# Unread TensorE products at the end of a feed-forward, in the attention's first half-steps and in its last group

### What is the reference?

```python
x = x + 0.5 * _L0_ffn_ref(_layernorm(x), router_w, router_b, w1, b1, w2, b2)
x = x + _L0_attn_ref(_layernorm(x), wq, wk, wv, wo_w, wo_b)
x = x + 0.5 * _L0_ffn_ref(_layernorm(x), router_w, router_b, w1, b1, w2, b2)

# _L0_attn_ref, 16 heads of 8 features
scores = jnp.einsum('bhqd,bhkd->bhqk', Q, K) / math.sqrt(DIM_K)
weights = jax.nn.softmax(scores, axis=-1)
out = jnp.einsum('bhqk,bhkd->bhqd', weights, V)

# _L0_ffn_ref, for each of the 16 experts
hmid = jax.nn.gelu(x @ w1e + b1e, approximate=False)
acc = acc + (hmid @ w2e + b2e) * ce[:, None]
```

### Which lines change?

Nothing that is read is computed in another way. What is added are products of 128 rows by 512 columns whose results nobody reads: three after the last expert of the first feed-forward, three after the transpose of its output and three after the early transpose; four in the attention's prologue, behind the rows and queries of group 0 and ahead of the last two pairs of the prologue's scores for maxima; three in each of the three half-steps of group 0 that have no values; and three in the second half-step of step 1 of the last group, just ahead of the first value product of that group, which waits until ScalarE has copied the sums of the group before. The wait on `s_init` moves ahead of the new four, since they write to the bank that ScalarE clears. All unread products of the attention now take an identity matrix as the stationary operand, where the kernel before took expert weights.

```diff
@@ ffn_phase
+        AT_END = 3
@@
-            def keep_busy(bank):
-
-                for _ in range(UNREAD):
+            def keep_busy(bank, n=UNREAD):
+
+                for _ in range(n):
                     nc.tensor.matmul(bank, w1h[:, 0:P], w1h[:, 0:BLK], start=True, stop=True)
@@
             blocks_loop(pe, step)
+            if first:
+                keep_busy(mid[:, 0, :], AT_END)
             transpose_y(NB - 1)
             if first:
+                keep_busy(mid[:, 0, :], AT_END)
                 for b in range(EARLY):
                     pe.wait_ge(s_h, NB + b + 1)
                     transpose_block(nc, cb[:, b, :], h_tok, b, ident, s_tp)
+                keep_busy(mid[:, 0, :], AT_END)
@@ attention_phase
+    BEFORE_SCORES, BESIDE_SCORES = 4, 3
@@
-            def keep_busy(n, columns=BLK):
+            def keep_busy(n, columns=BLK, bank=st_ps[:, 0, :]):
 
                 for _ in range(n):
-                    nc.tensor.matmul(st_ps[:, 0, 0:columns], busy_weights[:, 0:P], busy_weights[:, 0:columns],
-                                     start=True, stop=True)
+                    nc.tensor.matmul(bank[:, 0:columns], identr[:], busy_weights[:, 0:columns], start=True, stop=True)
@@
                     keep_busy(6)
                     rows_and_queries(0)
+                    pe.wait_ge(s_init, 3)
+                    keep_busy(BEFORE_SCORES, bank=acc[:])
                 elif (G, u) < (1, 1):
                     beside_max(G, u)
-            pe.wait_ge(s_init, 3)
-
@@ group(G, k, it)
                         H = 2 * (G * STEPS + s) + half - 3
-                        if H >= 0:
-                            values(H // 2 // STEPS, H // 2 // STEPS, H // 2 % STEPS, H % 2)
+                        if H < 0:
+                            keep_busy(BESIDE_SCORES, bank=acc[:])
+                            continue
+                        if (G, s, half) == (NGR - 1, 1, 1):
+                            keep_busy(BESIDE_SCORES, bank=ring[:, FINISH_SLOT, 1, :])
+                        values(H // 2 // STEPS, H // 2 // STEPS, H // 2 % STEPS, H % 2)
```

### Where does the old version spend its time?

One profiled execution on the slowest core, in us unless ns is written; L12 is line 12 of the kernel. 1 busy time (PEld: TensorE's weight loads), 2 busy tenths in 40 slices (PEclk: granted clock), 3 DMA queues, 4 the chain that ended last, 5 costly groups with the idle time before them and its releaser, 6 DMA issues. The chain is left out here.

```text
span 1119.0 us, 22942 instructions
## 1 busy us (share of the span) xinstructions
PE 1081.0 (97%) x8259; PEld 600.3 (54%) x8259; DVE 1007.1 (90%) x1411; ACT 926.8 (83%) x1663; POOL 49.1 (4%) x37
## 2 busy tenths in 40 slices
PE   8899999989999999999999999999999979999998
PEld 4687777844443344334434443444333447787876
DVE  6699898979899999999999999999995468988987
ACT  5788888842599999999999999999998748888886
POOL 5200000025100000000000000000000000000000
PEclk9899999999899999999999999999999999999999
DMA  8123322457100000000000000000000002233331
GB/s 214 35 94 93 92 88 84 151 185 243 66 11 1 11 11 11 2 11 11 11 2 11 11 11 2 11 11 2 1 2 1 1 1 62 95 100 98 94 98 53
DMA packets 38046, 58.51 MB, mean 52 GB/s; under 512 B 3808, under 2 KB 13152, under 8 KB 37920
## 3 DMA queue, kind: packets, MB, share of 16 engines
q1 hardware_dynamic: 37040, 56.05, 16.3%
q0 software_dynamic: 240, 0.79, 0.2%
q10 hardware_dynamic: 672, 0.42, 0.1%
HBM read 49.64 MB, written 9.70 MB: 53 GB/s over the span
## 5 line engine op out<-in xcount | busy, mean ns | idle before, releaser
L1095 DVE TENSOR_REDUCE at_mpart<-at_ring_ps 128x2 f32<-128x1024 f32 x512 | 583.0, 1217 | 7.2 <-PE at_ring_ps L1249 5.6
L1079 ACT ACTIVATE stage<-at_st_ps 128x512 f32<-128x512 f32 x1024 | 546.2, 597 | 44.2 <-PE at_st_ps L1273 28.0
L1283 PE MATMUL at_acc_ps<-stage,at_v 128*9 128x256 f32 x4096 | 319.6, 384 | 7.0 <-ACT at_acc_s L1013 7.0
L1273 PE MATMUL at_st_ps<-qm,kr 32*128 32x512 f32 x1024 | 325.7, 498 | 0.0
L1273 PEld LDWEIGHTS at_st_ps<-qm,kr 32*128 32x128 f32 x1024 | 159.3, 182 | 211.2 <-ACT stage L1079 147.3
L1249 PE MATMUL at_ring_ps<-kr,qm 32*128 32x512 f32 x1024 | 257.6, 499 | 1.5 <-DVE at_mpart L1095 1.5
L384 ACT ACTIVATE f_g<-f_mid_ps,b 128x512 f32<-128x512 f32 x256 | 176.7, 691 | 58.6 <-PE f_mid_ps L688 58.5
L547 DVE TENSOR_TENSOR f_gc<-f_g,f_c_all 128x512 f32<-128x512 f32 x236 | 163.3, 692 | 30.5 <-ACT f_g L384 15.2
L558 DVE TENSOR_TENSOR f_gl<-f_gc,f_gh 128x512 fp32r<-128x512 f32 x256 | 175.5, 685 | 0.4
L397 ACT CAST f_gh<-f_gc 128x512 fp32r<-128x512 f32 x256 | 156.2, 610 | 1.2 <-DVE f_gc L547 1.2
L1283 PEld LDWEIGHTS at_acc_ps<-stage,at_v 128*9 128x9 f32 x4096 | 61.5, 88 | 134.1 <-issue 71.8
(11 more groups left out here) (188 smaller groups left out, 576.9 us busy)
## 6 DMA issues: line engine op xcount, KB each, us to landing
f_c_all<-c_scratch SPq DMA_DIRECT2D x118, 256.0 KB, 3.1
stage<-in_w SPq DMA_DIRECT2D x8, 512.0 KB, 8.1
kr<-k_scratch SPq DMA_DIRECT2D x16, 256.0 KB, 4.1
qm<-q_scratch SPq DMA_DIRECT2D x16, 256.0 KB, 2.6
stage<-in_rope SPq DMA_DIRECT2D x4, 512.0 KB, 7.2
k_scratch<-stage SPq DMA_DIRECT2D x6, 256.0 KB, 2.9
q_scratch<-at_by_gpsimd_hi SPq DMA_DIRECT2D x6, 256.0 KB, 3.3
x_tok<-in_x SPq DMA_DIRECT2D x4, 256.0 KB, 6.3
```

The lines of the kernel that those rows point to most:

```text
L1079: nc.scalar.activation(probs[:, 2 * (T % DEEP) + head // 2, head % 2 * BLK:(head % 2 + 1) * BLK], st_ps[:, n % SCORES, :], ACT.Exp, scale= ...
L1095: nc.vector.tensor_reduce(part[:, 2 * pair:2 * pair + 2, t, c], ring[:, bank], AX_X, ALU.max).then_inc(s_red, 1)
L1273: nc.tensor.matmul(st_ps[:, n % SCORES, :], kr[rows, g, s * P:(s + 1) * P], qm[g][rows, :], start=True, stop=True).then_inc(s_st, 1)
L1283: mm = nc.tensor.matmul(acc[QUAD * h:QUAD * h + VW, at:at + HALF], v[:, s, g * HG + h, :], probs[:, 2 * ((G * STEPS + s) % DEEP) + h // 2, ...
```

### How fast was the old version?

| | value |
|---|---|
| median of 3 runs | 1120.23 us |
| lowest and highest | 1116.69 and 1120.94 us |
| the profiled execution's own time | 1120.93 us |
| its span | 1119.0 us |
| TensorE matmul (PE) busy | 1081.0 us, 97% |
| VectorE (DVE) busy | 1007.1 us, 90% |
| ScalarE (ACT) busy | 926.8 us, 83% |
| mean granted TensorE clock | 0.985 of full speed |

### What happened to the run time?

About level: a run takes 0.3% less time than it did.

| | kernel before | changed kernel |
|---|---|---|
| median of 20 runs each | 1118.69 us | 1115.52 us |
| ratio, with its 95% interval | | 0.997 (0.996 to 0.998) |
| profiled execution's own time | 1120.93 us | 1115.59 us |
| its span | 1119.0 us | 1113.6 us |
| mean granted TensorE clock | 0.985 | 0.994 |

The change is worth about 3.2 us, 0.3%. One run of the kernel before, at 4990.61 us, stands apart from all others; the median does not feel it. The other runs of the kernel before lie between 1113.85 and 1121.06 us, those of the changed kernel between 1114.83 and 1117.28 us. So the change narrows the spread as well: the fastest runs of the kernel before are as fast as the changed kernel's, and its profiled execution (1120.93 us) was one of the slowest of these.

What follows compares the result with a forecast made beforehand. VectorE and ScalarE were taken to lose time to TensorE's lower clock: 5.2 us in three places, less 1.4 us of added products, leaves 3.8; about 3.3 likely, so 1117.0 us, between 1113.4 and 1120.4.

Steps and rivals of the forecast that it cites:

- The attention's start gives 1.2 us: At the attention's start VectorE waits 0.96 us for a projection; holding full clock there was put at a 1.2 us gain.
- Group 0 gives 2.5 us, for 1.2 us of added products: In group 0 VectorE's reductions lost 2.5 us; added products cost 0.9 us in the prologue and 0.3 us in the half-steps.
- The last group gives 1.5 us, for almost nothing: In the last group ScalarE waits 1.86 us, 1.5 us of it winnable; the three added products fall into waits.
- Each place has 7 to 8 chances in 10, so 3.3 us are likely: Chance given to each of the three places that the clock holds; 3.8 us if all hold, about 3.3 us likely.
- What was right about the cost: Added products cost 1.4 us together; the feed-forward's nine and the last group's three fall into waits, 0.2 us.
- The low chance of a slower kernel (0.04): Whole kernel: chance 0.04 of being slower, against 0.76 within 0.5% and 0.2 faster by over 0.5%.
- Was it the operand?: Rival for the attention's older unread products: identity operand alone gives 3 us, without falls in group 0 and last group.
- Is it enough to fill the pauses?: Rival at the attention's start and group 0: any pause-filling products, even of 32 rows, hold the clock; 7.9 us to rotated tile.

### Why the prediction had the total right and its parts wrong

The forecast was 1117.0 us (3.2 us under the kernel before's 1120.2), and the medians of 20 runs show 1115.5 us, 3.2 us under 1118.7. The mechanism is the one forecast: full-array products that nobody reads keep TensorE's granted clock at its upper level. The split over the three places was wrong, and that the difference of the medians came out to a tenth of a microsecond is luck: the attention's start gave more than forecast, the two other places gave nothing on the whole, and the medians moved by 1.3 us more than the effect of the products at the attention's start that the traces show.

**Main cause.** The nine products at the end of the first feed-forward make the measured gain. With them alone added to the kernel before (and the identity matrix as stationary operand, which alone changed nothing), the ratio is 0.9972 (0.9951 to 0.9993) and the median 1115.59 us, the changed kernel's own time. With them alone taken out of the changed kernel, the ratio is 0.9996 (0.997 to 1.0023): nothing is left. The intervals of these two ratios are wide, but all kernels together say the same. The four kernels with the nine products have medians of 1115.16 to 1115.59 us, and 48 of their 52 runs lie under 1117 us; the three without them have medians of 1118.69 to 1119.50 us, and 24 of 88 runs lie there.

Their direct effect is seen in every trace. From the copy of the feed-forward's last output to that of the first rotated key tile it takes 9.57 to 9.67 us in the four traces without them (or with only 32 rows in them) and 7.86 to 7.87 us in the four with them, and 0.1 to 0.2 us more come on the way to group 0, the first of the attention's 16 groups (1.1 us in one trace, most of it a wait at full clock). TensorE does little between the last expert and the attention's first projections: in the kernel before, two sets of transposes of 0.65 us each in the 4.5 us ahead of them. Without the products the clock is at 0.50 when these projections run, and VectorE waits for the first of them, 0.72 and 0.96 us in the kernel before. That is the 1.70 us by which the first rotated tile came later there.

**"The attention's start gives 1.2 us": mis-sized.** It measured 1.9 us. The forecast took the one printed wait of VectorE (0.96 us) and some more; VectorE also waited 0.72 us for the first projection. The eight projections took 5.37 us where at full clock they take 3.67, a difference of 1.70 us. The Trainium skill ("TensorE: Matmul & The Clock Gate", Terms) puts the penalty of a stretch at half clock at half its length. The trace of the kernel before agrees in this place: 3.4 us at the lower level, 1.70 us lost. It is no price in general. With the nine left out of the changed kernel the clock was low for 6.8 us there, the projections took 3.05 us longer, and the first tile came only 1.80 us later.

**"Group 0 gives 2.5 us, for 1.2 us of added products": this step failed.** The 2.5 us were VectorE's missing busy time in one execution, in which the clock was low for 10.2 us, and the forecast took them for what every execution loses. In that one execution the net was about right: group 0 took 39.51 us, 1.19 us more than in the changed kernel, where 1.3 was forecast. But other executions of group 0 without the products had the clock low for 3.4 and 6.8 us, and group 0 then took 37.87 us, and 38.15 and 38.16 us. With the thirteen products and a full clock it takes 38.29 to 38.32 us in each of three traces. So the products win 1.2 us against the long fall and lose about 0.15 and 0.45 us against the two shorter ones. Taking them out left the median at 1115.16 us, ratio 0.9967 (0.9945 to 0.9988), no slower than the changed kernel. Their cost was also put too low in one term: three of them take 0.96 us where a half of a value product takes 0.62, so on TensorE they are 0.3 us longer in each half-step and not 0.1. What this alone costs the group was not measured.

**"The last group gives 1.5 us, for almost nothing": this step failed too.** The fall there is not one that every execution has. Of four traced kernels without the three products one had it (the kernel before, 40.24 us for the group), three did not (38.94, 38.96 and 38.97 us), with the same 0.57 us pause of TensorE ahead of it. What decides whether it comes is not shown. With the three products the group takes 39.22 us in every trace. So they cost 0.26 us each time and save 1.0 us net in the one case. The forecast had put them into a wait of TensorE and counted them as free; the batch takes 0.96 us, and TensorE stood still for ScalarE's copy only 0.57 us, which is the likely reason.

**"Each place has 7 to 8 chances in 10, so 3.3 us are likely": the sum does not give this.** Three quarters of the 5.2 us to be won, less the 1.4 us of cost, are 2.5 us, and 1117.7 us. And the chance was that the products hold the clock. They held it in every trace with all 128 rows; what varied was how much there was to be lost without them.

**What was right about the cost.** The nine products at the feed-forward's end cost nothing that can be seen: they fall into pauses between the output copy, the transposes and the start of the attention. From the output copy to ScalarE's next one it takes 2.73 us with and without them. The low chance of a slower kernel (0.04) fits this: even a place where the products won nothing lost under half a microsecond.

**Was it the operand?** No: with only the stationary operand changed the ratio is 1.0003 (0.9972 to 1.0035), and the clock still fell at the attention's start and in group 0.

**Is it enough to fill the pauses?** It was not in the one run that tried it: with the same number of products on 32 rows instead of 128, which take TensorE as long, the clock was at 0.50 at the attention's start and for 13.7 us in group 0, and that run took 1119.96 us. In the 4 us ahead of that fall TensorE was busy for 3.13 us; with products of 128 rows it was busy for 2.91 us in the same stretch, and the clock held. Group 0 of the kernel before fits this, but does not show it alone: ahead of its fall TensorE ran score products of 32 rows, and had pauses as well (busy 2.67 of 4 us).

**What stays open.** The direct effect of the nine products is 1.9 us, the medians moved by 3.2 us (the interval of the ratio, 0.2 to 0.4%, is 2.2 to 4.5 us). The rest may be falls that the shift made rarer or shorter elsewhere: the two traces without the nine and without the thirteen products had 10.2 and 6.8 us in group 0, the two with the nine and without the thirteen 3.4 and 6.8 us. The first 50 us of the program, which the change doesn't touch, had the clock low for 10.2 us in two traces, both without the nine, and for 3.4 us in the six others; the feed-forward's last output copy came at 227.64 and 227.66 us in the two and at 225.75 to 226.47 us in the six. One trace of each kernel is too little to show such a cause. With the nine taken out of the changed kernel, moreover, the trace is of one of the three fastest runs (1116.81 us, the median is 1119.5), so what made the slower ones slow was not traced. The Trainium skill ("TensorE: Matmul & The Clock Gate", What's actually happening) says that the monitor behind the clock is not tied to a kernel's start, so that the moment of the change differs from run to run. The traces agree in so far as the same code fell for different lengths, and in the last group once in four.

### What carries over to other kernels?

Price a throttled stretch by the engine that waits for TensorE there, and price the cure as well: the unread products were free here where TensorE had pauses for them, and cost about 0.3 us where a batch of 0.96 us met a pause of 0.57 us. Before counting a fall of the clock as lost time that can be won, look whether a second trace shows it; one that comes in some executions only is worth its price times its frequency. Look also where the traced run lies among all runs of its kernel: here the kernel before was traced in one of its slowest. And test the parts alone: here nine of twenty-five products did the work, and a kernel with only these was as fast.

### What did the runs show of the hardware?

Filling products of 32 rows kept TensorE about as busy as those of 128 rows (3.13 against 2.91 of the 4 us ahead of the fall in group 0) but did not keep its clock up: twenty-two of them left the granted clock at 0.50 in both places in the one trace of them, where as many of 128 rows held it at 1.00 in two traces (those of the changed kernel and of the one without the three products of the last group). A batch of three products takes 0.96 us with either number of rows. And the length of a fall varied in unchanged code: 3.4, 6.8 and 10.2 us in group 0 of four kernels whose group 0 had the same instructions, with lengths of that group between 37.87 and 39.51 us.
